# A four-layer transformer stack on one core: the dense stage cut into two halves of its tokens

### Which function is being tuned?

```python
x = x + _layernorm(_L0_attn_ref(_layernorm(x, axis=-1), ...), axis=-1)
x = x + _layernorm(_L0_ffn_ref(_layernorm(x, axis=-1), ...), axis=-1)
x = x + _layernorm(_L1_attn_ref(_layernorm(x, axis=-1), ...), axis=-1)
x = x + _layernorm(_L1_ffn_ref(_layernorm(x, axis=-1), ...), axis=-1)
...
# _L0_ffn_ref
g = jnp.einsum('th,ih->ti', xf, gate_w) * gate_s
u = jnp.einsum('th,ih->ti', xf, up_w) * up_s
hdn = jax.nn.silu(g) * u
out = jnp.einsum('ti,hi->th', hdn, down_w) * down_s
...
# _L1_attn_ref: time mixing (wkv: a scan over tokens of a running maximum and two decayed sums)
xk = h * tm_k + hh * (1 - tm_k)          # hh: h shifted by one token; xv and xr likewise
k = jnp.einsum('btc,dc->btd', xk, Wk)
v = jnp.einsum('btc,dc->btd', xv, Wv)
sr = jax.nn.sigmoid(jnp.einsum('btc,dc->btd', xr, Wr))
x = x + jnp.einsum('btd,cd->btc', sr * wkv(time_decay, time_first, k, v), Wo)
g = layer_norm(x, ln2_w, ln2_b)          # channel mixing
kf = jnp.square(jax.nn.relu(jnp.einsum('btc,fc->btf', xk2, Wck)))
kv = jnp.einsum('btf,cf->btc', kf, Wcv)
x = x + jax.nn.sigmoid(jnp.einsum('btc,dc->btd', xr2, Wcr)) * kv
```

### What was edited?

The dense stage is done for tokens 0 to 255 and for tokens 256 to 511 as two halves. A bank fill holds two pieces of 256 columns: gate and up of one chunk, or both channel halves of K, V or R. Twelve gate/up fills (six chunks for each half) and two down products run inside the loop of maxima, the down product of half 0 between the ninth and the tenth gate/up fill; that half's norms, and the scaling of half 1, are also done by VectorE inside that loop, at steps 40 to 60. The output product of the time mixing and the transposition after it go into the loop of pairs for half 0 (at pairs 11 and 13), and the output product of half 1 at pair 15. The scans run in two calls, the second starting from the last column of the first. The tanh and up pieces move from the tiles hB and z to four slots each in pp and aa. VectorE's order becomes the one in the last blocks of the diff.

```diff
+        H = T // 2
+        th = [pp[:, i // 2, 1 + H * (i % 2):1 + H * (i % 2 + 1)] for i in range(4)]
+        ut = [aa[:, i // 2, 1 + H * (i % 2):1 + H * (i % 2 + 1)] for i in range(4)]
...
+            order = [("T1", 0), ("T1", 1)] + [("GU", g) for g in range(9)] + [("DOWN", 0)] + [("GU", g) for g in range(9, NG)]
+            order += [("DOWN", 1), ("T2", 0), ("T2", 1)] + [(x, h) for h in range(2) for x in ("K", "V", "R")]
+            order += [("WO", 0), ("T3", 0), ("WO", 1)] + [("CK", q) for q in range(CKS)] + [("CR", 0), ("T3", 1)]
+            order += [("CK", q) for q in range(CKS, 2 * CKS)] + [("CV", 0), ("CR", 1), ("CV", 1)]
+            for h in range(2):
+                order += [("T4", h)] + [("S", h)] * shared + [("LG", h)]
+            return order + [("SD", h) for h in range(2)] * shared
...
-            N_DOWN = NT * NI
-            DOWN_FROM, DOWN_AFTER = 28, 12
-            V_LAG = 12
...
-            LAGS = {"t2": 3, "k": 5, "v": 7, "r": 9, "args": (8, 8, 10, 11)}
+            DENSE, DENSE_STEPS = 4 * NG + NT * NI, 54
+            GATE_AT = [FIRST + (4 * (g + 1 + 3 * (g >= 9)) * DENSE_STEPS - 1) // DENSE for g in range(NG)]
+            A0_AT, B0_AT, C0_AT, A1_AT, T2_AT = 40, 44, 48, 60, 60
...
+                    def gate_up_product(g, part):
+
+                        h, m = divmod(g, NI)
+                        n = P if m < NI - 1 else ILAST
+                        up, k = divmod(part, 2)
+                        to = fill("GU", g) if part == 0 else bank(number["GU", g])
+                        ins = pe.matmul(to[0:n, H * up:H * up + H], (wgate, wup)[up][:, k, m * P:m * P + n], hT[:, k, cols(h)],
+                                        start=(k == 0), stop=(k == 1))
+                        if part == 3:
+                            ins.then_inc(*B_mm.up(1))
+
+                    def down_product(h, i):
+
+                        j, k = divmod(i, NI)
+                        if i == 0:
+                            pe.wait_ge(*B_hid.to(NI * (h + 1)))
+                        to = fill("DOWN", h) if i == 0 else bank(number["DOWN", h])
+                        end, at = P if k < NI - 1 else ILAST, H * h + j * P
+                        ins = pe.matmul(to[:, j * C:(j + 1) * C], big[0:end, k, at:at + P], wdown[0:end, k, :],
+                                        start=(k == 0), stop=(k == NI - 1))
+                        if i == 2 * NI - 1:
+                            ins.then_inc(*B_mm.up(1))
...
+                    def dense_product(i):
+
+                        if i < 36:
+                            gate_up_product(i // 4, i % 4)
+                        elif i < 48:
+                            down_product(0, i - 36)
+                        elif i < 60:
+                            gate_up_product((i - 12) // 4, i % 4)
                         else:
-                            pe.wait_ge(*A_next.to(0))
...
-                        if doB and s < 4 * NI:
-                            gate_up_product(s // 4, s % 4)
-                        elif doB and s >= DOWN_FROM:
-                            n = N_DOWN - DOWN_AFTER
-                            for i in range(n):
-                                if s == DOWN_FROM + i * (STEPS - DOWN_FROM) // n:
-                                    down_product(i)
+                        if doB:
+                            at = s - FIRST
+                            for i in range(DENSE):
+                                if at == i * DENSE_STEPS // DENSE:
+                                    dense_product(i)
+                            if s == T2_AT:
+                                transposed("T2", 0, hB, B_h.to(1))
...
-                    if doB:
-                        for i in range(N_DOWN - DOWN_AFTER, N_DOWN):
-                            down_product(i)
...
-                            if m == LAGS["t2"]:
-                                transposed(F_T2, 1)
-                            for i, (n, w, at) in enumerate(((F_K, wk1, "k"), (F_V, wv1, "v"), (F_R, wr1, "r"))):
-                                if m == LAGS[at]:
-                                    pe.wait_ge(*B_xs.to(i + 1))
-                                    for k in range(NC):
-                                        channels(n + k, w, P, k * P, wkv[1 + i])
+                            if m == 1:
+                                transposed("T2", 1, hB, B_h.to(2))
+                            for at, stage, h in ((3, "K", 0), (3, "V", 0), (4, "R", 0), (5, "K", 1), (5, "V", 1), (6, "R", 1)):
+                                if m == at:
+                                    mixed(stage, h)
+                            for at, h in ((11, 0), (15, 1)):
+                                if m == at:
+                                    pe.wait_ge(*B_rwkv.to(h + 1))
+                                    tokens("WO", h, wkv[0], wo1, NC)
+                            if m == 13:
+                                transposed("T3", 0, hB, B_h.to(3))
                     if doA:
                         values(HKV - 1)
-                    if doB:
-                        pe.wait_ge(*B_rwkv.to(1))
-                        tokens(F_WO, wkv[0], wo1, NC)
                     if doP:
                         project_queries()
                     if doB:
-                        transposed(F_T3, 2)
+                        channel_keys(0)
+                        channel_receptance(0)
+                        transposed("T3", 1, hB, B_h.to(4))
                     if doP:
                         project_keys()
                     if doB:
-                        pe.wait_ge(*B_xs.to(4))
-                        for f in range(NF):
-                            channels(F_CK + f, wck, P, f * P, wkv[4])
-                        pe.wait_ge(*B_xs.to(5))
-                        tokens(F_CR, wkv[5], wcr, NC)
-                    if doB:
-                        pe.wait_ge(*B_kf.to(NF))
-                        tokens(F_CV, big, wcv, NF)
+                        channel_keys(1)
+                        channel_values(0)
+                        channel_receptance(1)
+                        channel_values(1)
...
+                    def gate_up(g):
+
+                        h, m = divmod(g, NI)
+                        n, i = P if m < NI - 1 else ILAST, g % 4
+                        src = bank(number["GU", g])
+                        act.wait_ge(*B_mm.to(made("GU", g)))
+                        if g == 0:
+                            act.wait_ge(*B_out.to(0))
+                        if g >= 4:
+                            act.wait_ge(*B_gate.to(g - 3))
+                        act.activation(th[i][0:n], src[0:n, 0:H], ACT.Tanh, scale=ghalf[0:n, m:m + 1])
+                        if g >= 4:
+                            act.wait_ge(*B_hid.to(g - 3))
+                        act.activation(ut[i][0:n], src[0:n, H:T], ACT.Copy, scale=gus[0:n, m:m + 1]).then_inc(*B_up.up(1))
+
...
-                    for m in range(NI):
-                        if m == 1 and doC:
...
-                            rows = P if m < NI - 1 else ILAST
-                            g, u = F_GU + 2 * m, F_GU + 2 * m + 1
-                            if m >= 2:
-                                act.wait_ge(*B_gate.to(m - 1))
-                            else:
-                                act.wait_ge(*B_hT.to(2))
-                            read(g, th[0:rows, m % 2, :], ACT.Tanh, ghalf[0:rows, m:m + 1], rows)
-                            if m >= 2:
-                                act.wait_ge(*B_hid.to(m - 1))
-                            read(u, ut[0:rows, m % 2, :], scale=gus[0:rows, m:m + 1], rows=rows)
+                            gate_up(g)
+                    if doB:
+                        transposed("T2", 0, LN1W, LN1B)
...
-                            if m == LAGS["t2"]:
-                                transposed(F_T2, LN1W, LN1B)
-                            if m == LAGS["k"]:
-                                for k in range(NC):
-                                    read(F_K + k, wkv[4][:, k, :])
-                            if m == LAGS["v"]:
-                                for k in range(NC):
-                                    read(F_V + k, wkv[5][:, k, :])
-                            if m == LAGS["r"]:
-                                for k in range(NC):
-                                    read(F_R + k, th[:, k, :], ACT.Tanh, 0.5)
-                            for i, t in enumerate((0, 1, 3, 2)):
-                                if m == LAGS["args"][i]:
-                                    act.wait_ge(*B_arg.to(i + 1))
-                                    act.activation(wkv[t], wkv[t], ACT.Exp).then_inc(*B_sc.up(1))
+                            if m == 1:
+                                transposed("T2", 1, LN1W, LN1B)
+                            for at, h in ((3, 0), (5, 1)):
+                                if m == at:
+                                    read("K", h, wkv[4][:, :, cols(h)], B_kc)
```

(143 more changed lines are left out.)

428 lines of the change are left out of this document (231 added, 197 removed).

### Where does the old version spend its time?

One profiled execution on the slowest core, in us unless ns is written; L12 is line 12 of the kernel. 1 busy time (PEld: TensorE's weight loads), 2 busy tenths in 40 slices (PEclk: granted clock), 3 DMA queues, 4 the chain that ended last, 5 costly groups with the idle time before them and its releaser, 6 DMA issues. The chain is left out here.

```text
span 1198.0 us, 12343 instructions
## 1 busy us (share of the span) xinstructions
PE 825.7 (69%) x4364; PEld 463.9 (39%) x4364; DVE 692.4 (58%) x1392; ACT 365.8 (31%) x571; POOL 416.4 (35%) x507
## 2 busy tenths in 40 slices
PE   5266855988889788797978879677773358507820
PEld 2132323453346434443564444236332136305610
DVE  6393034797664789676558885744525842503426
ACT  2004820206822230483304128620310211203412
POOL 1002500206723136375211636721163112263743
PEclk9697986999999899898989999889886669658975
DMA  2793123000013101001120000020610000007875
GB/s 70 253 302 116 45 87 84 1 3 20 36 56 95 57 21 68 15 35 47 60 76 18 25 9 28 36 66 18 249 36 0 1 0 1 20 15 218 190 192 192
DMA packets 75686, 85.70 MB, mean 72 GB/s; under 512 B 15301, under 2 KB 60352, under 8 KB 75620
## 3 DMA queue, kind: packets, MB, share of 16 engines
q1 hardware_dynamic: 66568, 76.98, 20.2%
q0 software_dynamic: 8192, 6.74, 3.0%
q10 hardware_dynamic: 864, 1.18, 0.3%
HBM read 43.10 MB, written 42.92 MB: 72 GB/s over the span
## 5 line engine op out<-in xcount | busy, mean ns | idle before, releaser
L1086 DVE TENSOR_REDUCE negmax<-psum 128x2 f32<-128x256 f32 (+3 forms) x256 | 193.4, 816 | 27.7 <-PE psum L687 26.1
L955 POOL TENSOR_SCALAR_AFFINE_SELECT probs<-probs 128x256 f32<-128x256 f32 x256 | 143.1, 584 | 170.2 <-ACT probs L841 167.8
L841 ACT ACTIVATE probs<-psum 128x1024 f32<-128x1024 f32 x128 | 125.0, 1038 | 218.6 <-PE psum L698 217.9
L685 PE MATMUL psum<-kst,qst 128*128 128x128 bf16 (+3 forms) x512 | 119.1, 305 | 61.9 <-DMA qst<-probs 36.4
L938 POOL TENSOR_TENSOR rsB<-veB,mhalf 128x4 f32<-128x4 f32 (+1 forms) x32 | 27.4, 856 | 244.8 <-DVE veB L457 244.8
L971 POOL DMA_INDIRECT slots_d<-routed,idx x96 | 93.9, 978 | 47.6 <-issue 27.7
L718 PE MATMUL psum<-probs,vaug 128*32 128x512 f32 (+3 forms) x1024 | 86.5, 482 | 26.6 <-POOL probs L955 19.3
L687 PE MATMUL psum<-causal,identb 128*128 128x128 bf16 x512 | 99.3, 222 | 0.0
L685 PEld LDWEIGHTS psum<-kst,qst 128*128 128x128 bf16 x512 | 50.3, 99 | 123.6 <-issue 55.0
L698 PE MATMUL psum<-qst,kst 128*128 128x512 bf16 (+2 forms) x384 | 75.2, 327 | 23.8 <-ACT probs L841 14.9
L963 POOL TENSOR_TENSOR big<-big,z 128x512 f32<-128x512 f32 (+1 forms) x24 | 30.6, 1276 | 109.4 <-ACT z L827 70.4
(11 more groups left out here) (236 smaller groups left out, 1407.2 us busy)
## 6 DMA issues: line engine op xcount, KB each, us to landing
heads_d<-hout SPq DMA_DIRECT2D x32, 256.0 KB, 2.0
probs<-in_we SPq DMA_DIRECT2D x20, 384.0 KB, 6.5
acc_d<-x SPq DMA_DIRECT2D x3, 2176.0 KB, 17.1
qst<-probs SPq DMA_DIRECT2D x42, 128.0 KB
probs<-acc_d SPq DMA_DIRECT2D x7, 512.0 KB, 7.7
slots_d<-x SPq DMA_DIRECT2D x1, 3468.0 KB, 17.8
big<-slots_d SPq DMA_DIRECT2D x32, 96.4 KB, 5.2
kst<-probs SPq DMA_DIRECT2D x42, 64.0 KB
```

Source lines behind the costliest of these rows:

```text
L685: pe.matmul(psum[:, to, 0:(i + 1) * P], qst[:, j, i * P:(i + 1) * P], kst[:, par, j // 2, 0:(i + 1) * P], start=True, stop=True)
L841: act.activation(probs[:, at + par, 0:OWN], pflat[:, 1024 * par:1024 * par + OWN], ACT.Exp, scale=SCALE).then_inc(*sc_exp.up(1))
L955: pool.affine_select(out=blocks, in_=blocks, compare_op=ALU.is_ge, fill=0.0, base=0, pattern=[[0, 2], [1, P]], channel_multiplier=-1).then ...
L1086: dve.tensor_reduce(negmax[:, i, 2 * j:2 * j + 2], psum[:, to:to + 2, 0:(i + 1) * P], AX.X, ALU.max, negate=True).then_inc(*mx_rd.up(1))
```

### What were the times without the change?

| | before |
|---|---|
| time, median of 3 runs | 1198.51 us (1196.69 to 1201.17) |
| profiled execution, time | 1199.77 us |
| profiled execution, span | 1198.0 us |
| mean granted TensorE clock | 0.864 |
| TensorE (PE) busy | 825.7 us, 69% |
| VectorE (DVE) busy | 692.4 us, 58% |
| GpSimd (POOL) busy | 416.4 us, 35% |
| ScalarE (ACT) busy | 365.8 us, 31% |

### Faster or slower?

New time over old: 1.0833, so slower.

| | before | after |
|---|---|---|
| time, median | 1199.84 us (4 runs) | 1299.38 us (1299.11 to 1299.95, 4 runs) |
| after / before | | 1.0833, 95% interval 1.0806 to 1.0860: slower |
| span of the profiled execution | 1198.0 us | 1298.2 us |
| mean granted TensorE clock | 0.864 | 0.834 |
| PE / DVE / ACT / POOL busy | 825.7 / 692.4 / 365.8 / 416.4 us | 850.1 / 726.1 / 378.5 / 398.9 us |

The account below looks back on a forecast made before the run. A serial chain through VectorE and TensorE, passing whole batches between them, was taken to set the end. Gains of 20 us net in three iterations, 10 and 2 us in the lone stage sum to 32 us: 1166 us, range 1138 to 1196.

Parts of the forecast that it names:

- The loop of maxima lengthens by 5 us.: Loop of maxima, each of three iterations: half 0's norms, scaling and statistics lengthen it by 5 us.
- the sum by one engine: Loop of maxima: about 8 us added to VectorE, of which its 7 us of slack take only a part.
- A net gain of 10 us for the iteration without a projection and 5 us for each of the two: Three iterations with attention: waits behind the pairs mostly go and time mixing starts earlier, net gain 20 us.
- 5 us at pair 11: Loop of pairs: TensorE's in-order wait for half 0's result costs some 5 us of time mixing's earlier start.
- the 14.3 us of waits and products behind the pairs: TensorE after the pairs: output product 4.02, wait 4.76, transposition 1.97, wait 3.58 us; most of it goes.
- 12 us from the lone dense stage: Lone dense stage: about 10 us from VectorE's wait for keys and values, 2 us from half 0's norms.
- The term for the keys and values: Lone dense stage: about 10 us of VectorE's 25.76 us wait goes, half 0's products running under half 1's time mixing.
- The term for the norms: Lone dense stage: 2 us gained because half 0's norms are no longer held to 910.40.
- The way in which the time could end on the other side: Waits at pairs 11 to 15 and gates in the loop of maxima cost 60 us: about 1232 us; slower 0.10.

### Why was the prediction wrong?

The forecast was 32 us faster; the kernel became about 100 us slower. The main cause of the slower time is not the halving but where the halves' work was put in streams that every engine takes in order: with five pieces of that work placed elsewhere, and everything still done in halves, the kernel took 1218.3 us (ratio to before 1.013) instead of 1299.4 (1.083), so about 81 of the 100 us are these placements. They fall into two parts, two in the loop of maxima (28.9 us together, once the others were moved) and three behind it (52.1 us).

**"The loop of maxima lengthens by 5 us."** It lengthened by 10.9, 18.6 and 18.9 us. The step that failed is the sum by one engine: 8 us of VectorE's work set against VectorE's 7 us of slack. VectorE's addition was sized well (9.5 us). TensorE's was put at nothing: 24 matmul records of the down product, which had run in 5.9 and 7.6 us beside batches 2 and 1 while the maxima went out by DMA, moved into the loop, and the wait for that DMA now stood empty (6.7 us). Its busy time there rose from 58.9 to 70.4 us. Gate and up products had been packed into the early steps, where VectorE is busy with the routing; spread over 54 steps they fill TensorE for 30 us, in which VectorE waits for scores, and then TensorE stands: 2.0 us for VectorE, busy with norms, and 4.1 us for GpSimd, whose last gate product for the second down product stands behind the routing's scattered rows (2.5 us beside batch 0, which has no routing and where the loop grew least). Each engine is busy for some 71 of 88 us, but they are full in different stretches, with three score buffers between them: the sum has to be made by stretches, not by totals. With the norms of the first half alone moved behind the loop it shortened by 1.9 to 4.4 us, with the second down product and its scaling alone by 5.7 to 9.6, with both (and the three waits below gone) by 9.3 to 13.4. How much of that is TensorE's load, VectorE's norms or the wait for GpSimd was not separated further.

**"A net gain of 10 us for the iteration without a projection and 5 us for each of the two" that have one.** Net means that the loop's 5 us are taken off already, so the stretch behind the loop was to gain some 15, 10 and 10 us. It lost 5.9, 22.4 and 26.4 us (batches 2, 1 and 0). The step that failed is that one wait was counted, 5 us at pair 11, and the order of the other engines was not followed. There were three places, each with its own measured price. First, VectorE now reaches the norm for the next projection early and stands 18.5 us for GpSimd, which has the deviation in its stream behind the masks of pair 5; the second half's K waits behind VectorE, and pair 6 waits behind K. Moving that one instruction to pair 3 gave 16.3 us. Second, TensorE waits 6.6 to 8.0 us for each half's time mixing at pairs 11 and 15, with the attention's later products behind each; the output products moved behind the pairs gave 17.0 us. Third, the second half's transposition at the end of an iteration waits 7.8 us for a bank that VectorE reads only after the attention's norm; the read moved forward gave 13.0 us. Together they gave 52.1 us and brought the stretch back to 446.0 us, against 444.9 in the kernel before.

Of the 14.3 us of waits and products behind the pairs that the forecast wanted to win, 7.4 came in the iteration without a projection and none in the other two, while the loop of pairs grew by 13.3, 21.1 and 24.6 us. The Trainium skill, in "PSUM — Partial Sum Buffer", section "Engine vs sequencer instructions", says that the queues of ScalarE, VectorE and GpSimd are strictly first in, first out and that matmuls keep program order; the trace agrees: beside batch 1 the second half's K waited 6.67 us and the scores of pair 6 behind it started at 584.01 us, although ScalarE had by 573.06 us read the scores of pair 5, whose place they take.

**"12 us from the lone dense stage", 10 from the wait for keys and values and 2 from the norms.** It gave 5.4 us (178.4 to 173.0). The term for the keys and values was sized about right: the wait of 25.76 us became 13.20. The term for the norms had the wrong sign. The first half's norm did come sooner, 45.4 us after the stage's start instead of 60.0, though its two norms waited 5.3 and 5.5 us for GpSimd. The second half's came 7.7 us later than the whole batch's had: its down product waited 15.58 us for the last gate product on GpSimd, which stands behind 21 of the routing's 24 row scatters (8 in the kernel before), and then took 8.66 us. VectorE also waits 6.09 us for the second half's last transposition (2.87 before), which stands behind the first half's keys and receptance in TensorE's stream.

The way in which the time could end on the other side was named with the right mechanism, waits in order at pairs 11 to 15 and gates in the loop, and with a price of 60 us, but with a chance of one in ten; it did not name GpSimd's slot, which had the loop of pairs stand for the projection, or the bank at the end of the iteration. The trace before gave a reason to weigh it more: GpSimd's slot at pair 6 cost VectorE 1.12 us of wait there, so it fitted the time at which VectorE came to it, 31 us behind the loop of maxima; the change brought VectorE there after 15.5 us and left the slot where it was.

Why each edit in the loop by itself hardly changed the time (4.5 and 1.8 us) is shown in part: with the second down product moved alone, the loop was 7.4 us shorter and the rest 4.1 us longer beside batch 1, since VectorE's chain started later and then stood 18.95 us for the same GpSimd slot. The remaining 1.3% over the kernel before was not taken apart; with the five pieces moved, the loops beside batches 1 and 2 are still 4.8 and 4.9 us longer than before and the three stretches behind the loops 12.8 us in all.

### What carries over to other kernels?

When a stage is cut into halves and woven into another stage's instruction streams, follow the first and the last half through every engine's order, GpSimd's and the bank order included: a wait there costs not only its engine but all the work queued behind it. Count added work by stretch for both engines of a producer and consumer loop, and ask what idle time the moved work had been filling. Several such waits can each hide what another edit gives back: two edits that gave 4.5 and 1.8 us alone gave 28.9 us together, once three other waits were gone.

### What did the runs show of the hardware?

A wait of TensorE was paid a second time by its clock here. After the wait of 4.10 us for GpSimd the first four records of the second down product took 2.07 us, where sixteen of that shape took 4.01 us in the lone stage; the granted clock was 0.70 in the 4.8 us before 521.23, 0.59 in the 4.8 us behind it, between the two levels of 1.2 and 2.4 GHz, and 1.00 in the next 5 us. Over the program, busy time of TensorE rose from 825.7 to 850.1 us at a mean clock of 0.834; with the five pieces placed elsewhere, at 0.863, it was 827.1 us for the same products in halves, so in this kernel pieces of 256 columns cost TensorE's busy time next to nothing by themselves. Its weight loads, which overlap the products, rose from 463.9 to 553.3 us.
